# Feed-forward weights of a vision-transformer block issued by SP beside the tables of tile 4 instead of by ACT one step later

### What is the reference?

```python
h = _L0_tok_ref(x, W_lin, b_lin, cls_token)             # patches @ W_lin.T + b_lin, a token ahead
h = concatenate([broadcast(cls_tok), h], axis=1)        # (64, 198, 192)
h = h + _L0_attn_ref(_layernorm(h), w_qkv, w_proj, b_proj)   # 12 heads of 16, rope on q and k, softmax
h = h + _L0_ffn_ref(_layernorm(h), w_in, g_in, w_out, g_out)

def weight_quant(w):
    scale = 1.0 / maximum(mean(abs(w)), 1e-5)
    return clip(round(w * scale), -1, 1) / scale
def bitlinear(x, w, g):
    return activation_quant(rmsnorm(x, g)) @ weight_quant(w).T
# _L0_ffn_ref: up, gate = split(bitlinear(x, w_in, g_in)); bitlinear(silu(gate) * up, w_out, g_out)
```

### Which lines change?

`load_ffn` moves from ACT's program to SP's. SP calls it at step 3, right after `prepare(4)`, which issues the table load of tile 4, and ahead of its step 4, which begins with the placing of tile 0. ACT called it at the start of its step 4. Sizes, destinations and the semaphore stay as they were.

```diff
@@ sync engine
+            def load_ffn():
+                for t, d in ((win, win_d), (wout, wout_d)):
+                    sp.dma_start(t, d).then_inc(loaded_ffn, 16)
+                for t, d in ((gin, gin_d), (gout, gout_d)):
+                    sp.dma_start(t[0:TT, :], d).then_inc(loaded_ffn, 16)
+                    sp.dma_start(t[TT:128, :], d[0:128 - TT, :]).then_inc(loaded_ffn, 16)
+
...
                 for i in tile_at(s + 1):
                     prepare(i)
+                if s == SUM_STEP - 4:
+                    load_ffn()
                 for i in at(PROJ_AT, s - 7):
                     store(i)
@@ scalar engine
-            def load_ffn():
-                for t, d in ((win, win_d), (wout, wout_d)):
-                    act.dma_start(t, d).then_inc(loaded_ffn, 16)
-                for t, d in ((gin, gin_d), (gout, gout_d)):
-                    act.dma_start(t[0:TT, :], d).then_inc(loaded_ffn, 16)
-                    act.dma_start(t[TT:128, :], d[0:128 - TT, :]).then_inc(loaded_ffn, 16)
-
             act.wait_ge(setup_pool, SETUP_POOL)
             for s in range(-1, STEPS):
-                if s == SUM_STEP - 3:
-                    load_ffn()
```

### What did one profiled run look like?

How to read it: one execution, slowest core, us unless ns; L and a number is a source line. 1 busy time by engine, 2 the same in 40 slices (tenths; PEclk the granted TensorE clock), 3 DMA queues, 4 the chain that set the end, 5 groups by cost and what they waited for, 6 DMA issues and landing times.

```text
span 1227.2 us, 36712 instructions
## 1 busy us (share of the span) xinstructions
PE 1175.8 (96%) x12229; PEld 839.3 (68%) x12229; DVE 960.5 (78%) x2335; ACT 870.0 (71%) x1736; POOL 890.6 (73%) x1605
## 2 busy tenths in 40 slices
PE   6699999999999999999999999999999999999887
PEld 5566766776767767767776776776776776766556
DVE  3455787887788888888888888888888888888786
ACT  1145677777677777777777777777777787778686
POOL 3755687877677787777787777777777788776354
PEclk9889999999899999999999999999999999999899
DMA  7434433443334443444434434344343444322010
GB/s 199 138 94 112 112 95 95 130 117 94 108 96 119 118 120 91 117 127 111 124 89 120 114 99 113 91 130 108 109 122 93 117 122 114 90 80 71 28 50 29
DMA packets 201611, 129.17 MB, mean 105 GB/s; under 512 B 55114, under 2 KB 200725, under 8 KB 201333
## 3 DMA queue, kind: packets, MB, share of 16 engines
q1 hardware_dynamic: 198852, 123.70, 37.2%
q10 hardware_dynamic: 2576, 3.14, 1.0%
HBM read 66.57 MB, written 10.70 MB: 63 GB/s over the span
## 4 chain that ended last, share of the span: by engine, by line
PE 80%; DMA 6%; DVE 5%; ACT 3%; issue 2%; SPq 2%; POOL 2%; ACTq 0%; POOLq 0%; DVEq 0%
PE turn L535 15%; PE score L593 12%; PE turn L615 10%; PE turn L553 10%; PE turn L644 6%; PE score L573 5%; PE turn L602 5%; DMA qkT<-nmaxT 4%; PE turn L623 3%; DVE nmax L935 3%; PE turn L561 2%; PE turn L662 2%; PE turn L624 2%; PE turn L517 2%; PE turn L545 2%
## 5 line engine op out<-in xcount | busy, mean ns | idle before, releaser
L935 DVE TENSOR_REDUCE nmax<-score 99x8 f32<-99x1584 f32 x192 | 347.3, 1809 | 165.3 <-PE score L573 165.3
L744 ACT ACTIVATE prob<-score 99x1584 f32<-99x1584 f32 x192 | 286.4, 1492 | 95.4 <-PE score L593 95.1
L535 PE MATMUL turn<-wlin,xp 128*128 128x192 f32 x1188 | 228.0, 344 | 8.0 <-DMA xp<-in_x 8.0
L535 PEld LDWEIGHTS turn<-wlin,xp 128*128 128x128 f32 x1188 | 198.9, 197 | 18.1 <-issue 8.8
L593 PE MATMUL score<-qkT 32*99 32x198 f32 x3072 | 179.2, 347 | 12.8 <-DVE nmax L935 7.7
L615 PE MATMUL turn<-prob,vaug 99*32 99x198 f32 x3072 | 168.3, 338 | 0.0
L1122 POOL TENSOR_TENSOR yg<-early,gout 128x512 f32<-128x512 f32 x99 | 125.8, 1271 | 46.9 <-ACT yr L808 41.5
L593 PEld LDWEIGHTS score<-qkT 32*99 32x99 f32 x3072 | 116.1, 161 | 56.0 <-issue 39.3
L553 PE MATMUL turn<-wqkv,xT 96*128 96x384 f32 x396 | 151.7, 506 | 0.0
L767 ACT ACTIVATE xiT<-turn 96x256 bf16<-96x256 bf16 x99 | 37.5, 379 | 128.6 <-PE turn L633 128.4
L615 PEld LDWEIGHTS turn<-prob,vaug 99*32 99x32 f32 x3072 | 80.9, 109 | 63.7 <-issue 37.1
(11 more groups left out here) (94 smaller groups left out, 2406.1 us busy)
## 6 DMA issues: line engine op xcount, KB each, us to landing
xp<-in_x SPq DMA_DIRECT2D x63, 588.0 KB, 5.1
qkT<-qkd SPq DMA_DIRECT2D x84, 192.0 KB, 2.5
tab<-joined SPq DMA_DIRECT2D x98, 112.0 KB, 2.7
orec<-rden_kept SPq DMA_DIRECT2D x192, 49.5 KB
out<-h SPq DMA_DIRECT2D x99, 96.0 KB, 3.0
onum<-osb SPq DMA_DIRECT2D x64, 99.0 KB, 2.6
vaug<-vt SPq DMA_DIRECT2D x30, 148.5 KB
onum<-osb SPq DMA_DIRECT2D x64, 49.5 KB, 2.3
```

What stands on the lines that cost most here:

```text
L535: last = pe.matmul(turn[:, k, 0:D], xp[:, c, place:place + TILE], wlin[:, c, :], start=(c == 0), stop=(c == KC - 1))
L744: act.activation(prob[:, :, 4 * g:4 * g + 4, :].rearrange("p t r n -> p r t n"), score[0:TT, :, 0:2 * TOKENS].rearrange("p r (t n) -> p r ...
L935: dve.tensor_reduce(nmax[:, b % 2, :, g:HEADS:GROUPS].rearrange("p t r -> p r t"), score[0:TT, :, 0:2 * TOKENS].rearrange("p r (t n) -> p ...
```

### How fast was the old version?

| what | value |
|---|---|
| time, median of three runs | 1231.29 us |
| the profiled execution's own time | 1228.96 us |
| its span in the profile | 1227.2 us |
| TensorE busy, share of the span | 1175.8 us, 96% |
| GpSimd / ScalarE / VectorE busy | 73% / 71% / 78% |
| mean granted TensorE clock | 0.986 |
| the six weight loads are issued by ACT | 24.04 to 26.50 us |
| step of the chain of waits: DMA `qkT<-qkd` | starts at 29.75 us, 11.71 us long |

### Faster or slower?

Run time went down by 0.53%.

The kernel after takes 1225.42 us (median of 20 runs), the kernel before 1232.53 us in the runs beside it: ratio 0.9947, 95% interval 0.993 to 0.9965. It is faster by 0.35 to 0.7%. Two slow runs of the kernel before, of 1620.18 and 1857.68 us, are left out of the ratio.

A forecast was written before the change was run, and what follows sets the result against it. At about 20 to 42 us the prediction took GpSimd, waiting for transposed queries and keys, as the bound, not TensorE. Saving 7 of 7.8 us of waits gave 1231.3 - 7 = 1224.3 us; it predicted 1224.5 us, 1221.0 to 1229.0.

The forecast's parts named there:

- The placement of tile 0 then lands near 28: At the start, with weights through by 26.5 us, tile 0's queries and keys land about when GpSimd comes to them.
- Of the 7.8 us of waits I count 7: GpSimd's two waits for placed queries and keys: 7 us counted as saved, 4.9 us of the longer alone as weak case.
- Some of the slow clock also goes, inside the same sum: TensorE's granted clock of 0.50 after idling at 30 to 35 us: partly removed, counted within the 7 us.
- The head start carries to the end: TensorE, 96% busy and nearly full after 60 us, should carry an earlier start to the end: 1231.3 - 7 = 1224.3 us.
- SP does not stall: The six weight issues fall on SP while idle, between its table load by 17.84 us and tile 0's placement at 24.67.
- The feared case: SP cannot issue past undrained weights: tile 0's placement lands some 3 us later, for 1234 us; slower given 0.04.

### Why was the prediction right, and where its steps failed?

The forecast was 1224.5 us from 1231.3 (range 1221 to 1229), and 1225.42 was measured, ratio 0.9947 (0.993 to 0.9965). The main cause is the one it named: the 1.5 MB of weights no longer run together with the first placements of queries and keys. Issued 6.1 us earlier, they pass in a gap of the DMA engines, and GpSimd's rounding of tile 1 (the second of its kind), which before started at 41.51 us behind its placement, starts at 36.92 without a wait. That the total came within 1 us of the forecast is in part luck: the start gave less than the 7 us counted on, and a higher granted clock of TensorE gave some of the rest.

- **The cause is when the weights are issued: right for the start, and open whether SP adds something.** With SP issuing the weights but as late as ACT had, the kernel took 1234.35 us against 1232.4 of before (ratio 1.0011, 0.9992 to 1.0031). With ACT issuing them one step earlier, GpSimd's roundings came at 31.75 and 37.40 us, as with SP, and the kernel took 1228.09 against 1230.56 us (0.9978, 0.9953 to 1.0003): a smaller gain in the median than with SP, and an interval that still includes no change.
- **"The placement of tile 0 then lands near 28": this step failed.** GpSimd began to round it at 31.29, after a wait of 3.23 us (tile 1's, forecast near 33, had its last packets at 35.8 us, in time for its rounding). I had taken the weights as bytes at a rate, 1.5 MB at 233 to 280 GB/s, to end near 26.5 us, and most of them had landed by 27. But 29 of the 128 rows of each gain are a piece of their own, and the 2 KB packets of the longer gain trickled on at some 24 GB/s until 30 us, with the end of the placement behind them. With the rows cut into 64 and 64 the rounding began at 28.68 us, the first score maximum (VectorE's first over attention scores, where the start ends) came 7.0 us ahead of before, and the ratio was 0.9926 (0.9898 to 0.9954). So the landing that was forecast could be had, with another cut of the gains.
- **"Of the 7.8 us of waits I count 7": the term was mis-sized.** GpSimd's waits for the placement fell from 7.8 to 4.1 us, the second rounding came 4.59 us earlier, and the first score maximum 1.76 us in one trace and 4.1 us in a second one of the same kernel (counted there from ACT's copy of tile 0, since executions begin at slightly different times).
- **"Some of the slow clock also goes, inside the same sum": half right, and not inside that sum.** In the kernel before, half clock at 35 to 40 us stands beside a placement that lasts until 41.46, so the chain does not run through it. Once the placement is quicker, the chain runs through TensorE, still at half clock: 3.84 us for an embedding that takes 1.95. With twelve matmuls whose result nobody reads put into TensorE's wait the clock stayed at 1.00, the first maximum came 2.34 us earlier and the median fell to 1222.52 us, from 1226.87.
- **How 1.8 to 4.1 us at the start became 5 to 7 in the median.** On one chip the means were 1232.55 us (23 runs of before) and 1227.49 (12 runs of after), with mean granted clocks 0.9847 and 0.9865. Within each kernel the runs lie on a slope of about 0.9 us for 0.001 of mean clock (fitted to all runs here). That gives, as an estimate, 1.6 us of the 5.1 to the clock, and 3.4 at equal clock, within what the traces show at the start. The other kernels agree: at equal clock they differ from before by +0.7 us (SP issuing late), -1.8 (the old order with the gains cut evenly), -1.8 (ACT issuing early), -3.9 (the matmuls in the wait) and -6.1 (after with the gains cut evenly), and the first score maximum, counted from the copy of tile 0, moved by +3.2, -1.1, -1.7, -4.3 and -7.2 us, in the same order. The forecast did not hold this clock as a term of its own. Which stretches of half clock fall out, and whether by more than chance outside the start, is not shown: there is a trace for two executions of after and one of before only.
- **The head start carries to the end: right.** From 71 us on the distance between the traces of before and after stays at 1.55 us until past 170 us. It changes by more than 0.4 us only where one of them has a wait with half clock behind it that the other has not, or has for a shorter time. The second trace of after is 3.9 us ahead at 170 us and 3.6 at the last maximum, counted from the copy of tile 0.
- **SP does not stall: right, and so the loss did not come.** The feared case was that SP cannot issue past the weights. It issued them in 17.96 to 20.25 us and the placement at 24.67 as before. The stall was in the kernel before, where the issue of tile 1's placement took 3.52 us, against 0.65 after.

### What carries over to other kernels?

Look in the first microseconds for a stretch in which the DMA engines idle right before a crowd, and issue there what is not needed until later; at the start of this kernel it made little difference which engine did. Then look at the shape of each piece as well as at its bytes: a small transfer with an awkward number of rows can hold up everything queued behind it, and here cutting it evenly moved the first score maximum by another 5 us in the trace, in part because TensorE then kept its full clock. Judge a half-per-cent change by the medians of many runs with their granted clocks, not by the ends of two traces.

### What did the runs show of the hardware?

- A piece of 29 rows of 2 KB was still arriving at 30 us, at some 24 GB/s, 3 us after most of the weights had landed, and a placement issued behind it took 6.56 us, in place of the 3.82 that it took behind pieces of 64 rows.
- The even pieces took longer to issue: 0.60 to 0.67 us each from SP, in place of 0.26 to 0.39, and 0.52 to 1.02 us from ACT, in place of 0.32 to 0.42.
- A wait of TensorE of 1.7 us near 1150 us was followed by half clock in one trace of after (0.73 and 0.59 granted at 1150 to 1160 us) and by none in the other (1.00). Where a wait of 2.1 or 1.7 us was followed by half clock in only one of the traces of before and after, their distance jumped by 3.7 and 5.1 us. The mean granted clock of the 20 runs of after goes from 0.983 to 0.994, their times from 1231.46 to 1219.61 us. The Trainium skill (TensorE: Matmul & The Clock Gate, "Part 1: The HAM clock gate (the "warmup" mystery)") says that how many matmuls of the same kernel run at the slow clock at its start varies from run to run; the two traces of after vary in the same way, with 0.55 and 0.67 granted at 35 to 40 us.
- Twelve matmuls whose result nobody reads, in a wait that they do not lengthen, kept the clock at 1.00 where it had fallen to 0.55.
